# Two experts a batch instead of three in the mixture layer of a four-layer kernel, with the batches sorted on chip

### What does this kernel compute?

```python
# _expert_outputs: pre = h @ w1[e] + b1[e]; act = tanh (e=0), gelu (e=1), silu (e=2); out = act @ w2[e] + b2[e]
def _L2_ffn_ref(h, gate_w, gate_b, w1, b1, w2, b2):        # h: (64, 32, 512), three experts, top 2
    vision_len = int(s * 0.3)
    text_strength = jnp.mean(jnp.abs(h[:, vision_len:, :]), axis=(1, 2), keepdims=True)
    vision_strength = jnp.mean(jnp.abs(h[:, :vision_len, :]), axis=(1, 2), keepdims=True)
    modality_ratio = text_strength / (vision_strength + 1e-08)
    router_input = jnp.concatenate([h, jnp.broadcast_to(modality_ratio, (b, s, 1))], axis=-1)
    gate_scores = jax.nn.softmax(router_input @ gate_w + gate_b, axis=-1)
    top_val, top_idx = jax.lax.top_k(gate_scores, TOP_K)
    top_val = top_val / (jnp.sum(top_val, axis=-1, keepdims=True) + 1e-08)
    expert_out = _expert_outputs(h, w1, b1, w2, b2)
    moe_out = jnp.zeros_like(h)
    for i in range(TOP_K):
        j = top_idx[:, 0, i]                               # the experts of a batch are those of its token 0
        moe_out = moe_out + top_val[..., i:i + 1] * expert_out[j, batch_idx]
    return moe_out
...
x = x + _L0_ffn_ref(_L0_cond_ref(x, ...), ...)             # grouped conv over 512, dense 512x512
x = x + _L1_ffn_ref(_L1_cond_ref(x, ...), ...)             # 32x32 mix a batch, dense + 8 rank-16 adapters, sparsemax
x = x + _L2_ffn_ref(_L2_cond_ref(x, ...), ...)             # 32x32 mix a batch, the experts above
x = x + _L3_ffn_ref(_L3_cond_ref(x, ...), ...)             # 32x32 mix a batch, dense 512x512
```

### What does the change do?

Layer 2 is replaced by `route`. While layer 1 runs, TensorE computes the condition and the gate logits of layer 2 for the group finished before (`cond2`, `gate`); the condition, x and the split w1 are stored to scratches in DRAM. One group (the seventh) stays where it is and goes through all three experts, 3 passes. Meanwhile the gates of all 16 tiles are finished, and the other 56 batches are ordered by the expert that each leaves out, with scans on VectorE; one matmul turns the order into a row of indices. The engines load indices and expert numbers from that row into registers. The seven sorted groups take 2 passes each, and 2 extra passes serve the two groups in which the class changes: 3 + 14 + 2 = 19. For each sorted group the condition, x, the coefficients and the mixing matrices of layer 3 are gathered by batch from DRAM (8 transfers each), and each of the 16 passes after the third loads its own w1, high and low, 128 partitions of 16 KB (2 MB), into one of three places. w2 stays in SBUF and is picked by a register. As the expert of a pass is known only on the chip, ScalarE applies two functions (three in the extra passes) and writes all but one result to a spare place. Layer 3 works in sorted order and stores y batch by batch. Layers 1 and 3 are no longer loops.

```diff
+DENSE = GROUPS - 2
+SORTED = GROUPS - 1
+SLOTS = SORTED * GT * TB
+EXTRA = 2
+TARGETS = SLOTS + EXTRA * GT * TB
+PASSES = E2 + 2 * SORTED + EXTRA
+EXTRA_AT = PASSES - 2 - EXTRA
+UNITS = SORTED + EXTRA
+E_AT = TARGETS
+F_AT = E_AT + 2 * SORTED + EXTRA
...
+def unit_of(p):
+    if p < E2:
+        return 0
+    if p < EXTRA_AT:
+        return 1 + (p - E2) // 2
+    return SORTED + p - EXTRA_AT if p < EXTRA_AT + EXTRA else UNITS
...
+        def cond2(pe, n):
+            h, tt = n // GT, n % GT
+            pe.wait_ge(mix2_in[h % 2], 16 * TB * (h // 2 + 1))
+            pe.wait_ge(x_new, 2 * GROUPS + n + 1 + FIRST)
+            pe.wait_ge(c_sum, min(4 * GROUPS, 2 * GROUPS + n))
+            if n > GT * DENSE:
+                pe.wait_ge(c2_sum, n - 1)
+            elif n:
+                pe.wait_ge(c2_sum, n)
             for c in range(C):
...
+        def gate(pe, n):
+            if n == 0:
+                pe.wait_ge(const_in, 16 * CONST_IN)
+            pe.wait_ge(abs_done, n + 1)
+            for c in range(C):
+                pe.matmul(ps[6][:, LOGITS + 4 * n:LOGITS + 4 * n + E2], gate_cond(n)[:, c * P:(c + 1) * P], gate_raw[:, c, :],
+                          start=(c == 0), stop=(c == C - 1))
+            pe.matmul(ps[6][:, ABS + 2 * TB * n:ABS + 2 * TB * (n + 1)], ones[:, :],
+                      absum[:, n % GT, :, :].rearrange("p k b -> p (k b)"), start=True, stop=True).then_inc(gate_mm, 1)
...
+        def order_row(pe):
+            pe.wait_ge(order_done, 1)
+            pe.matmul(ps[7][0:1, ORDER_AT:ORDER_AT + TARGETS], order[0:TARGETS, :], ident[0:TARGETS, 0:TARGETS],
+                      start=True, stop=True).then_inc(order_mm, 1)
...
+        def expert_in(pe, p, halves_of=(0, 1)):
+            q = unit_of(p)
+            for k in halves_of:
+                if k == 0 and p == first_pass(q):
+                    unit_ready(pe, q)
+                if k == 0 and p >= E2:
+                    pe.wait_ge(w1_in[p % E2], 16 * (p // E2))
+                pe.wait_ge(act_f, 2 * p + k + 1)
                 for f in (2 * k, 2 * k + 1):
                     for c in range(C):
                         for a, w in THREE:
                             mm = pe.matmul(ps[SIDE[k]][:, (f % 2) * GR:(f % 2 + 1) * GR],
+                                           (w1h, w1l)[a][:, p % E2, c, f * P:(f + 1) * P], (ch, cl)[w][q % 2][:, c, :],
                                            start=(c == 0 and (a, w) == THREE[0]),
                                            stop=(c == C - 1 and (a, w) == THREE[-1]))
                 mm.then_inc(pre_mm, 1)
...
+        def expert_act(act, p, slots, halves_of=(0, 1)):
+            if p == 1:
+                act.wait_ge(c2_sum, 2 * GROUPS)
+            for k in halves_of:
+                n = 2 * p + k + 1
                 act.wait_ge(pre_mm, n)
                 act.wait_ge(act_lo, n)
+                for i, (e, dump) in enumerate((slots, slots[::-1])[k]):
+                    if len(slots) == E2 and i:
+                        act.wait_ge(dumped, 4 * (p - EXTRA_AT) + 2 * k + i)
+                    for f in (2 * k, 2 * k + 1):
+                        at = f if dump is None else bass.ds(dump * (2 * 2 + f % 2 - f) + f, 1)
+                        out = af[:, at, :]
+                        a = act.activation(out if dump is None else out.rearrange("p f r -> p (f r)"),
+                                           ps[SIDE[k]][:, (f % 2) * GR:(f % 2 + 1) * GR], FUNCTION[e],
+                                           bias=b1c[:, e * C + f:e * C + f + 1])
+                    if len(slots) == E2 and i < 2:
+                        a.then_inc(dumped, 1)
                 a.then_inc(act_f, 1)
+                if p >= 2:
+                    act.wait_ge(out_mm, 4 * GROUPS + GT * (p - 1))
                 act.wait_ge(act_f, n + FIRST)
+                act.activation(ah[p % 2][:, 2 * k:2 * k + 2, :], af[:, 2 * k:2 * k + 2, :], ACT.Copy)\
+                   .then_inc(act_hi, 1)
...
+        def sort_batches(dve, link):
+            without = ps[7][:, 2 * TILES * E2:ORDER_AT].rearrange("p (n e) -> p n e", e=E2)
+            for e in range(E2):
+                link(dve.tensor_tensor_scan(cum[:, e, :], ones[:, 0:SLOTS], without[:, :, e],
+                                            -1.0 if e == 0 else cum[:, e - 1, SLOTS - 1:SLOTS], ALU.mult, ALU.add))
+            link(dve.tensor_tensor(pos3, cum, without.rearrange("p n e -> p e n"), ALU.mult))
+            link(dve.tensor_reduce(pos, pos3.rearrange("p e n -> p n e"), AX.X, ALU.add))
...
+            dve.scalar_tensor_tensor(out=picked, in0=pos, scalar=aims[:, 1:2], in1=batch_of, op0=ALU.is_equal,
+                                     op1=ALU.mult, accum_out=order).then_inc(order_done, 1)
...
+        def load_w1(sp, p, e):
+            sp.wait_ge(pre_mm, 2 * (p - E2) + 2)
+            sp.dma_start(w1[:, p % E2].rearrange("p h c d -> p (h c d)").bitcast(F32),
+                         w1_d[bass.ds(e, 1)].rearrange("a p n -> (a p) n")).then_inc(w1_in[p % E2], 16)
...
+        def gather_cond(sp, q, batches):
+            for s in range(GT * TB):
+                tt, k = s // TB, s % TB
+                if k == 0 and q > 1:
+                    sp.wait_ge(c_lo, 4 * GROUPS + GT * (q - 1) + tt + 1)
+                sp.dma_start(cf[:, tt, :, :].rearrange("p c r -> p (c r)")[:, k * C * S:(k + 1) * C * S],
+                             c2_d[bass.ds(batches[s], 1)].rearrange("a p m -> (a p) m")).then_inc(c_in[tt], 16)
...
+        def route_sync(sp):
+            store_x1(sp, SORTED)
+            for tt in range(GT):
+                store_gate_cond(sp, GT * SORTED + tt)
+            sp.wait_ge(xb_done, 2 * GT * GROUPS)
+            sp.dma_start(bias[:, :, :].rearrange("p e d -> p (e d)"),
+                         t["b2"].to_broadcast([P, E2 * D])).then_inc(bias_in, 16)
...
+            sp.wait_ge(coef_done, 1)
+            sp.dma_start(coef_d.rearrange("(t b) r e -> (b r) t e", b=TB), coef[:, :, :]).then_inc(coef_out, 16)
+            for tt in range(GT):
+                sp.wait_ge(c2_out[tt], 16 * SORTED)
+            sp.wait_ge(x1_out, 16 * SORTED)
+            sp.wait_ge(w1_out, 16 * (GROUPS - 2))
+            sp.wait_ge(gate_mm, 2 * GROUPS)
+            sp.wait_ge(table_done, 1)
+            batches = batch_values(0)
+            for q in range(1, UNITS + 1):
+                experts = [sp.value_load(table[0:1, expert_at(p):expert_at(p) + 1], min_val=0, max_val=E2 - 1)
+                           for p in range(first_pass(q), last_pass(q) + 1)]
+                if q > 1:
+                    load_w1(sp, first_pass(q), experts[0])
+                    batches = batch_values(slot_of(q, 0))
+                gather_cond(sp, q, batches)
+                if q == 1:
+                    load_w1(sp, first_pass(q), experts[0])
+                if not SORTED <= q < UNITS:
+                    g = sorted_of(q)
+                    gather_x(sp, g, batches)
+                    if q == 1:
+                        sp.wait_ge(coef_out, 16)
+                    gather_coef(sp, g, batches)
+                    load_w1(sp, last_pass(q), experts[1])
+                    sort_mixed(sp, g, batches)
+            sp.wait_ge(sorted3_out, 16 * (SLOTS + 1))
+            sp.dma_start(rowbias_d[3].rearrange("(b o) -> b o", o=S), sorted3_d[:, S * S:AGG]).then_inc(rows3_out, 16)
+            sp.wait_ge(bias_new, E2 * GT * GROUPS)
+            sp.dma_start(bias[:, 0, :], t["bias3"].to_broadcast([P, D])).then_inc(bias_in, 16)
+            for k in (6, 7):
+                n, par, _, piece = fixed_piece(k)
+                load_piece(sp, n, par, piece)
+            sp.wait_ge(rows3_out, 16)
+            for v in range(2):
+                load_mix(sp, Group(3, 0, v))
+                load_rowbias(sp, Group(3, 0, v))
...
         def store_y(sp, G):
+            if G.g < SORTED:
+                batches = batch_values(GT * TB * G.g)
             for tt in range(GT):
                 sp.wait_ge(x_new, G.x_count(tt))
+                if G.g < SORTED:
+                    for k in range(TB):
+                        sp.dma_start(out_b[bass.ds(batches[TB * tt + k], 1)].rearrange("a r d -> (a r) d"),
+                                     x[S * k:S * (k + 1), G.rows(tt), :]).then_inc(y_out[tt], 16)
+                    continue
                 if ends(G, tt):
...
+                def route(pe):
+                    gate(pe, GT * SORTED - 1)
+                    expert_in(pe, 0, (0,))
+                    for tt in range(GT):
+                        cond2(pe, GT * SORTED + tt)
+                    expert_in(pe, 0, (1,))
+                    expert_in(pe, 1, (0,))
+                    for tt in range(GT):
+                        gate(pe, GT * SORTED + tt)
+                    expert_in(pe, 1, (1,))
+                    expert_out(pe, 0, None)
+                    gate_top(pe)
+                    expert_in(pe, 2)
+                    order_row(pe)
```

(134 more changed lines are left out.)

737 lines of the change are left out of this document (474 added, 263 removed).

### What does the profiler show before the change?

One profiled execution on the slowest core, in us unless ns is written; L12 is line 12 of the kernel. 1 busy time (PEld: TensorE's weight loads), 2 busy tenths in 40 slices (PEclk: granted clock), 3 DMA queues, 4 the chain that ended last, 5 costly groups with the idle time before them and its releaser, 6 DMA issues.

```text
span 548.8 us, 10168 instructions
## 1 busy us (share of the span) xinstructions
PE 539.5 (98%) x3444; PEld 488.9 (89%) x3444; DVE 288.9 (53%) x839; ACT 199.4 (36%) x346; POOL 221.0 (40%) x172
## 2 busy tenths in 40 slices
PE   9889999999999999999999999999999999999998
PEld 7678988999999898998998988989989989888886
DVE  3865565576776775462472554434623723553432
ACT  2622123233433273262451640822624516423220
POOL 3354566555555452131321331512313114336664
PEclk9979999999999999999999999999999999999999
DMA  7984753112211230000000000000000000302222
GB/s 289 257 282 155 254 199 91 50 54 94 55 50 56 67 99 1 11 4 1 13 0 2 13 1 2 11 0 12 0 0 14 0 1 1 108 1 90 99 83 96
DMA packets 24608, 35.90 MB, mean 65 GB/s; under 512 B 10152, under 2 KB 14888, under 8 KB 24552
## 3 DMA queue, kind: packets, MB, share of 16 engines
q1 hardware_dynamic: 23328, 32.06, 18.7%
q10 hardware_dynamic: 1248, 3.42, 1.9%
HBM read 30.46 MB, written 5.01 MB: 65 GB/s over the span
## 4 chain that ended last, share of the span: by engine, by line
PE 93%; DVE 3%; DMA 2%; ACT 1%; issue 1%; POOL 0%; ACTq 0%; DVEq 0%; POOLq 0%
PE bank L359 25%; PE bank L375 24%; PE bank L295 15%; PE bank L307 10%; PE bank L264 7%; PE bank L257 4%; DMA mix_kernels<-in_kern 2%; PE bank L322 2%; PE bank L331 1%; PE bank L341 1%; DVE cond_f L442 1%; PE bank L784 1%; DVE mix_kernels_split L742 1%; PE bank L289 1%; PE bank L315 0%
## 5 line engine op out<-in xcount | busy, mean ns | idle before, releaser
L595 POOL TENSOR_TENSOR cond_lo<-cond_f,cond_hi 128x512 fp32r<-128x512 f32 x64 | 91.9, 1437 | 155.9 <-ACT cond_hi L383 151.6
L1227 POOL TENSOR_TENSOR act_lo<-act_f,act_hi 128x512 fp32r<-128x512 f32 x48 | 62.3, 1298 | 118.2 <-ACT act_hi L415 118.2
L359 PE MATMUL bank<-cond_lo,w_hi 128*128 128x256 f32 x384 | 109.3, 285 | 0.0
L383 ACT ACTIVATE cond_hi<-cond_f 128x512 fp32r<-128x512 f32 x64 | 40.2, 628 | 186.5 <-DVE cond_f L446 140.5
L359 PE MATMUL bank<-cond_hi,w_hi 128*128 128x256 f32 x384 | 107.9, 281 | 0.0
L359 PE MATMUL bank<-cond_hi,w_lo 128*128 128x256 f32 x384 | 107.7, 281 | 0.0
L490 DVE SCALAR_TENSOR_TENSOR x_rows<-bank,coef,x_rows 128x512 f32<-128x512 f32 (+1 forms) x48 | 35.4, 750 | 97.5 <-PE bank L375 96.9
L607 POOL TENSOR_TENSOR x_rows<-x_rows,ffn_bias 128x512 f32 (+1 forms) x48 | 64.2, 1339 | 38.6 <-DVE act_f L522 38.6
L359 PEld LDWEIGHTS bank<-cond_lo,w_hi 128*128 128x128 f32 x384 | 72.4, 188 | 0.4
L359 PEld LDWEIGHTS bank<-cond_hi,w_hi 128*128 128x128 f32 x384 | 72.3, 188 | 0.4
L359 PEld LDWEIGHTS bank<-cond_hi,w_lo 128*128 128x128 f32 x384 | 72.4, 189 | 0.0
(11 more groups left out here) (172 smaller groups left out, 962.0 us busy)
## 6 DMA issues: line engine op xcount, KB each, us to landing
windows<-in_windows SPq DMA_DIRECT2D x12, 512.0 KB, 5.9
stage<-in_w SPq DMA_DIRECT2D x12, 512.0 KB, 4.2
x_rows<-in_x SPq DMA_DIRECT2D x8, 512.0 KB, 6.9
rowbias<-rowbias_scratch SPq DMA_DIRECT2D x30, 128.0 KB, 3.1
out<-x_rows SPq DMA_DIRECT2D x15, 256.0 KB, 2.0
windows<-in_windows ACTq DMA_DIRECT2D x4, 512.0 KB, 7.5
stage<-in_l1row SPq DMA_DIRECT2D x6, 259.0 KB, 6.6
mix<-mix_scratch SPq DMA_DIRECT2D x96, 8.0 KB, 1.6
```

Of the source, the lines that this page charges most:

```text
L359: mm = pe.matmul(ps[SIDE[k]][:, (f % 2) * GR:(f % 2 + 1) * GR], (w1h, w1l)[a][:, e, c, f * P:(f + 1) * P], (ch, cl)[w][G.j][:, c, :], star ...
L383: act.activation(ch[G.j][:, :, tt * P:(tt + 1) * P], cf[:, tt, :, :], ACT.Copy).then_inc(c_hi, 1)
L595: pool.tensor_tensor(cl[G.j][:, :, tt * P:(tt + 1) * P], cf[:, tt, :, :], ch[G.j][:, :, tt * P:(tt + 1) * P].bitcast(F32), ALU.subtract).t ...
L1227: pool.tensor_tensor(al[buf][:, 2 * k:2 * k + 2, :], af[:, k, :, :], ah[buf][:, 2 * k:2 * k + 2, :].bitcast(F32), ALU.subtract)\
```

### How long did it take before?

| | |
|---|---|
| time, median of 3 runs | 553.32 us (553.11 to 555.69) |
| the profiled execution | 550.88 us, its span 548.8 us |
| TensorE matmul busy | 539.5 us (98%) |
| VectorE, ScalarE, GpSimd busy | 288.9 us (53%), 199.4 us (36%), 221.0 us (40%) |
| granted TensorE clock, mean | 0.991 of full speed |
| DMA | 35.90 MB, mean 65 GB/s |

### What happened to the run time?

Change in run time: +2.3%.

The changed kernel takes 566.9 us (median of 4 runs, 561.2 to 569.3) against 553.2 us (550.7 to 555.7): the ratio is 1.023, with a 95% interval of 1.014 to 1.032 (the medians alone would give 1.025). It is slower, although its span holds five passes of an expert fewer.

A forecast was written before the change was run, and what follows sets the result against it. The prediction took TensorE to bound the kernel where the change acts: 553.3 us less 49 us saved plus 22 us given back made 526 us, range 507 to 553 us, with 0.88 for faster by over 0.5%.

The forecast's parts named there:

- The work removed: Layer 2: eight groups out, 300.6 us; 19 passes, 16 conditions and 16 gates back, 251.6 us; saving 49 us.
- the list of what is given back: Losses against the saving: 10 and 4 us after the third pass, 4 us in layer 3, 4 us in layer 1.
- the handover: Layer 2, third pass to fourth: TensorE waits for indices, register loads, gathers and w1; about 10 us, 4 more next pass.
- The strongest rival: Layer 2's sorted passes: w1 stream at only 150 GB/s adds 12 us a pair, about 620 us; slower 0.09.
- Layer 3: Layer 3: 13 transfers a group instead of 7, 5.9 us against about 6.6 us a group; 4 us lost.

### Why was the prediction wrong?

The forecast was 526 us, faster; the kernel took 566.9 us against the 553.2 us of before, slower, at a ratio of 1.023. The main cause is the order of the transfers on SyncE's one queue around the two extra passes. VectorE adds the expert biases of the seventh sorted group to x while the sixth is multiplied, and x and coefficients of the seventh are listed behind the two extra units. VectorE waited 31.5 us for them, TensorE 22.7 us behind it. With only these 16 transfers issued earlier the kernel took 546.4 us (ratio 0.987), and layer 2 259.4 us instead of 276.7. A second part is ScalarE's order: it splits the condition of the next unit behind all three functions of an extra pass, and TensorE or SyncE's next gathers wait for that. With only this order changed the kernel took 553.6 us, the long wait 17.9 us. With both, and eight other transfers moved back, it took 537.0 us (ratio 0.968), and layer 2 250.4 us. No edit takes any work away. VectorE's own order was not varied; its code waits for the same x before it adds the first extra pass, so by the code later bias sums would move the wait there and not end it.

- **The work removed was sized right.** Forecast were 11.33 us a pass, measured 11.24. The conditions of layer 2, moved into layer 1, cost 0.89 us a tile (0.94 forecast), and a gate 1.02 us (1.33 forecast, from a pair of matmuls with 3 columns), so about 6 us less in 16 tiles. Layer 1 grew by 29.1 us: 14 conditions and 14 gates are 26.7 us of it, the rest idle time (4 us forecast).
- **The step that failed is the list of what is given back.** It counted one wait inside layer 2, at the handover from the unsorted group to the sorted ones (14 us), and took the passes after it as full. By its terms layer 2 would take some 234 us; it took 276.7 us. TensorE's idle time in layer 2 is 41.7 us, 27.7 us more than counted, and the other 15 us are slow matmuls. The handover is 9.5 us of the idle time (waits of 5.3, 1.6 and 2.6 us), not far from the 14 us forecast, though its largest part was another one: VectorE splits the last pieces of w2 only behind its chain of gates and sorting. Some 4 us are small waits in the stream, and 27.8 us lie in two waits (22.7 and 5.1 us) at the extra passes, which the forecast did not have.
- **The lower clock was a term at nothing.** The 19 passes at 11.24 us and about 6 us of other matmuls in layer 2 (four conditions at 0.89 us, two gates at 1.02 us and the small ones of the sort) make some 220 us; busy time there was 235.0 us. For some 11 of these 15 us the granted clock accounts (an estimate: busy time in stretches of 5 us, times the share of the clock that was missing); the rest is not separated. At the start of layer 2 half a first product of a pass, that by w1 (24 matmuls), took 4.91 us, against 5.65 us for a whole one; before it, at the end of layer 1, TensorE had waited 2.2 and 1.3 us and run mostly gates, matmuls of 3 and 8 columns. More slow matmuls stand at the handover. Only about 3.5 us belong to the two waits at the extra passes: half a second product, that by w2, behind the long one took 4.72 us, where a whole one takes 5.59 us, and the first product behind the short one 7.29 us instead of 5.65. With the long wait gone the busy time was still 235.3 us, and 234.3 us in the kernel of 537.0 us, so the slow matmuls are a cost beside the waits and hardly one of them. The Trainium skill (TensorE: Matmul & The Clock Gate, Part 1: The HAM clock gate) says that "the default state is throttled, and activity releases the throttle"; the granted clock of 0.50, the lower of the two levels (1.2 GHz), from 430 to 444 us, where TensorE ran nothing, agrees.
- **The strongest rival was the wrong one.** It had the stream of w1 fall behind at 150 GB/s. In the stream of sorted passes the DMA engines moved 235 GB/s, 2 MB landed in a median of 8.1 us (11 forecast), and with half of each w1 left out the kernel still took 560.5 us and kept a wait of 21.9 us; layer 2 was 3.4 us shorter.
- **Layer 3 was the right mechanism at half the size.** Forecast were 4 us for 13 issues a group instead of 7; it grew by 8.6 us, and with whole-tile stores in its place the kernel took 557.4 us, 9.4 us less, and layer 3 58.8 us instead of 67.1. The forecast set 5.9 us of issues beside 6.6 us of matmuls a group, which by themselves would lose nothing. The issues took 6.3 us, and the sum left out what SyncE does between them, such as loading eight batch numbers into registers: from one group's stores to the next's lie 9.0 to 10.2 us, where TensorE needs 7.4 us. The Trainium skill (DMA: Bandwidth & Descriptors, Issuing engines are not separate DMA queues) calls the time to initiate a transfer "usually small relative to the DMA itself". Here it is near a third of it: stores of 64 KB follow each other every 0.49 us (3.96 us for eight) and land in 1.6 us, and one after another the issues bind.

With the order repaired 11 us are left between 537.0 us and the forecast of 526. In the trace of that kernel layer 2 took 250.4 us, 16 us more than its terms give: about 14 us are slow matmuls (234.3 us busy against 220), 2 us idle time. Layer 3 took 6 us more than forecast, layer 1 6 us less.

### What carries over to other kernels?

When work is moved onto an in-order queue, write down for each consumer where in the queue its data is listed and what the entries ahead of it wait for; the bytes and the count of issues do not show this. Look above all at turns that break the pattern (extra passes, last groups): a prefetch that is one turn ahead in the steady stream was two turns late there, and cost as much as two passes. Price an in-order queue by its period in the trace, with what it does between issues, and take slow matmuls as a term of their own: here some 15 us in 277, which stayed when the long wait was gone. When a long wait is removed, look for the shorter ones that it hid, such as the 6.5 us here.

### What did the runs show of the hardware?

The transfers of the changed kernel (KB each, median us from issue to landing):

```profile
w_rows<-w_scratch SPq DMA_DIRECT2D x16, 2048.0 KB, 8.1
...
cond_f<-c_scratch SPq DMA_DIRECT2D x72, 64.0 KB, 3.0
...
x_rows<-x_scratch SPq DMA_DIRECT2D x56, 64.0 KB, 1.9
out<-x_rows SPq DMA_DIRECT2D x56, 64.0 KB, 1.6
...
coef_sorted<-coef_scratch SPq DMA_DIRECT2D x56, 0.4 KB, 1.5
sorted_scratch<-mixed_scratch SPq DMA_DIRECT2D x56, 4.1 KB, 5.0
```

- A load of 2 MB (128 rows of 16 KB) landed in 8.1 us with gathers in flight beside it, and took SyncE 0.35 us to issue. Eight gathers of 64 KB took it 3.6 to 5.5 us, mostly about 4, eight of 0.4 KB 3.8 us. For these transfers into SBUF what the issuing engine paid went with their number and hardly with their size.
- Eight copies of 4 KB from DRAM to DRAM took SyncE 5.4 to 6.0 us, and one landed in 5.0 us, against 1.9 us for 64 KB of x and 3.0 us for 64 KB of the condition into SBUF.
- Between the end of the table of indices on VectorE (255.95 us) and SyncE's first gather (260.20 us) lie 4.3 us without an issue, in which SyncE loads eight batch numbers and two expert numbers into registers (the load of the eight alone is 0.74 us there, with eight short register operations of 0.15 us behind it).
- Between its activations in layer 2 ScalarE shows 21 table loads of 1.28 us; each extra pass, some 10 us of work on ScalarE, has two.
